# A third dense head from the fifth chunk on, with rings of dense units and the dense marks made ahead of the index rows

**Trace summary.** The page is one execution under the profiler, slowest core; times in us unless marked ns, Lnnn a source line. Parts: engine busy times, 40 slices in busy tenths (PEclk is TensorE's granted clock), DMA queues, the critical chain, the costliest instruction groups (busy, mean ns, idle before and its releaser), DMA issues.

```text
span 5378.4 us, 65538 instructions
## 1 busy us (share of the span) xinstructions
PE 3517.8 (65%) x15800; PEld 2195.5 (41%) x15800; DVE 3580.8 (67%) x12857; ACT 2956.7 (55%) x7782; POOL 3849.6 (72%) x3654
## 2 busy tenths in 40 slices
PE   4234455557768857677778857677778746567656
PEld 2122233334445434444445534344445534344445
DVE  5687768887887687767777687767877755412211
ACT  4357545665564465575574565575575534434443
POOL 0377777777766677777777677777777777777774
PEclk6555565568868868868878868868878968878766
DMA  5244334342332343242242343242242212212111
GB/s 124 69 118 126 97 93 113 101 117 76 94 92 77 97 116 89 85 125 73 86 115 77 95 119 90 85 120 80 82 118 68 65 55 67 62 57 67 58 52 30
DMA packets 219534, 474.57 MB, mean 88 GB/s; under 512 B 76996, under 2 KB 89988, under 8 KB 218116
## 3 DMA queue, kind: packets, MB, share of 16 engines
q0 software_dynamic: 116736, 239.31, 15.8%
q1 hardware_dynamic: 102422, 231.08, 15.8%
HBM read 450.06 MB, written 20.05 MB: 87 GB/s over the span
## 4 chain that ended last, share of the span: by engine, by line
DVE 30%; POOL 23%; PE 17%; issue 15%; ACT 13%; DMA 2%; DVEq 1%; SPq 1%; POOLq 0%; ACTq 0%
POOL rows L692 23%; ACT rows L843 7%; DVE arena L1072 4%; PE small L1594 4%; DVE arena L1061 2%; DVE arena L1055 2%; PE acc L1492 2%; DVE hot_f L1243 2%; PE s_bank L1504 2%; DVE e_ring L1082 2%; PE wide L1562 2%; DVE rows L1325 1%; PE wide L1429 1%; PE wide L1571 1%; DVE arena L1046 1%
## 5 line engine op out<-in xcount | busy, mean ns | idle before, releaser
L692 POOL DMA_INDIRECT rows<-in_tables,row_i x3648 | 3849.2, 1055 | 1470.4 <-issue 1468.3
L843 ACT ACTIVATE rows<-rows,weight 128x128 f32<-128x128 f32 x3648 | 1088.5, 389 | 307.3 <-DMA rows<-in_tables,row_i 307.0
L1504 PE MATMUL s_bank<-turned_parts,select 128*128 128x384 bf16 x1920 | 487.8, 369 | 303.9 <-ACT e_ring L787 302.9
L1594 PE MATMUL small<-rows,ident 128*128 128x128 f32 x3648 | 645.6, 351 | 45.7 <-DVE rows L1325 45.2
L1594 PEld LDWEIGHTS small<-rows,ident 128*128 128x128 f32 x3648 | 629.8, 267 | 74.5 <-issue 73.3
L1492 PE MATMUL acc<-e_ring,t_ring 128*128 128x384 f32 x1280 | 614.0, 565 | 9.7 <-issue 8.5
L1325 DVE TENSOR_TENSOR rows<-rows 128x1024 f32<-128x1024 f32 x228 | 277.8, 1218 | 488.8 <-ACT rows L843 488.5
L1571 PE MATMUL wide<-ident,prob 128*128 128x128 f32 x1440 | 280.9, 340 | 487.3 <-ACT prob L829 486.7
L1562 PE MATMUL wide<-k_t,q_t 64*128 64x512 f32 (+3 forms) x960 | 465.3, 604 | 105.1 <-issue 99.7
L1082 DVE SCALAR_TENSOR_TENSOR e_ring<-m_bank,e_ring 128x384 f32<-128x384 f32 x640 | 351.5, 549 | 229.5 <-PE m_bank L1515 97.1
L1515 PE MATMUL m_bank<-turned_parts,select 128*128 128x384 bf16 x640 | 233.2, 364 | 398.4 <-DVE e_ring L1082 397.1
(11 more groups left out here) (180 smaller groups left out, 5517.6 us busy)
## 6 DMA issues: line engine op xcount, KB each, us to landing
b_ring<-bc_rows SPq DMA_DIRECT2D x192, 384.0 KB
c_ring<-bc_rows SPq DMA_DIRECT2D x192, 384.0 KB
rows<-in_tables,row_i POOLq DMA_INDIRECT x3648
t_ring<-in_dense_tables SPq DMA_DIRECT2D x160, 256.0 KB
bc_rows<-bc_f SPq DMA_DIRECT2D x48, 384.0 KB
arena<-in_x SPq DMA_DIRECT2D x11, 1024.0 KB, 11.7
arena<-in_x SPq DMA_DIRECT2D x3, 896.0 KB
out<-out_s SPq DMA_DIRECT2D x36, 32.0 KB
```

Of the source, the lines that this page charges most:

```text
L692: nc.gpsimd.indirect_dma_start(rows[:, i % SLOTS, j, :], None, tables, bass.IndirectOffsetOnAxis(ap=row_i[:, g % AHEAD, at:at + 1], axis=0 ...
L843: last = nc.scalar.mul(rows[:, at, j, :], rows[:, at, j, :], weight[:, g % AHEAD, h, j:j + 1])
L1504: mm = nc.tensor.matmul(s_bank[:, 0:CH], select[:, c, :], turned_parts[:, n % 2, d, i, :], start=(i == 0), stop=(i == 2))
L1594: mm = nc.tensor.matmul(small[:, 0:ROW], ident[:], rows[:, slot(g, h), j, :], start=(j == 0), stop=(j == FOLDED - 1))
```

**Starting point.**

| | before |
|---|---|
| median of 3 runs | 5380.41 us (5377.17 to 5383.56) |
| profiled execution | 5380.23 us, span 5378.4 us |
| GpSimd (POOL) busy | 3849.6 us, 72% |
| VectorE (DVE) busy | 3580.8 us, 67% |
| TensorE (PE) busy | 3517.8 us, 65% |
| ScalarE (ACT) busy | 2956.7 us, 55% |
| mean granted TensorE clock | 0.749 |

**Task.**

```python
def _pk(x, Wq_pk, pk_keys):
    q = (x @ Wq_pk).reshape(b, n, P, HEADS, DIM_KEY).transpose(2, 0, 1, 3, 4)
    sim = jnp.einsum('pbnhd,pkhd->pbnhk', q, pk_keys)
    scores, idx = jax.lax.top_k(sim, PK_TOPK)
    ...
    score = (scores[0][..., :, None] + scores[1][..., None, :]).reshape(b, n, HEADS, PK_TOPK * PK_TOPK)
    final_scores, pk_idx = jax.lax.top_k(score, FINAL_TOPK)
    final_indices = jnp.take_along_axis(index, pk_idx, axis=-1)
    final_scores = jax.nn.softmax(final_scores, axis=-1)
    return (final_scores, final_indices)
...
k = jnp.einsum('bnhk,bnhkd->bnhd', kv_scores, keys_table[ind])
v = jnp.einsum('bnhk,bnhkd->bnhd', kv_scores, values_table[ind])
sim = jnp.einsum('bihd,bjhd->bhij', q, k)
...
attn = jax.nn.softmax(sim, axis=-1)
out = jnp.einsum('bhij,bjhd->bhid', attn, v)
```

**Patch.** The dense heads become a function of the chunk: none in chunks 0 and 1, heads 0 and 4 in chunks 2 and 3, heads 0, 4 and 7 from chunk 4 on. With that 20 dense units become 28, and 228 gathers become 204. The buffers by parity of the chunk become rings of units (five for the prepared parts, four for the sums). To make room, the scan is done in place in a ring of four (the buffers for its result are gone), the look-ahead of index rows goes from 6 tiles to 5, and the table ring from two parts of 4 to three of 2 (128 KB each). In a tile's ranking the dense pieces come ahead of the index rows, and the dense pieces are no longer held back by the look-ahead.

```diff
-DENSE_HEADS = (3, 7)
+THIRD_FROM = 4
+DENSE_HEADS = (0, 4, 7)
+TURNED_SLOTS = 5
+ACC_SLOTS = 4
...
-AHEAD = 6
+AHEAD = 5
 SLOTS = 3
-TABLE_SLOTS = 2
-TABLE_PART = 4
+TABLE_SLOTS = 3
+TABLE_PART = 2
...
+def dense_heads(n):
+
+    return () if n < DENSE_FROM else DENSE_HEADS[:2] if n < THIRD_FROM else DENSE_HEADS
...
-    dense = [(COUNTS, 0), (PARTS, 0)] + [(what, d) for d in range(2) for what in (MARK, RANKS)]
-    return halves + pairs + rows + (dense if dense_tile(g) else []) + [(SOFTMAX, 0)]
+    dense = [(COUNTS, 0), (PARTS, 0)] + [(what, d) for d in range(len(dense_heads(g // 3)))
+                                       for what in (MARK, RANKS)]
+    return halves + pairs + (dense if dense_tile(g) else []) + rows + [(SOFTMAX, 0)]
...
+        summed_units = sum(x is not None for x in DENSE[:max(0, k - 2)]) // KEY_CHUNKS
         if k < len(DENSE):
-            units = len(DENSE_HEADS) * KEY_CHUNKS + DENSE_LAG
-            n = DENSE_FROM + k // units
-            left = units - k % units
-            steps = 12 * n + 3 - step
+            n = next(n for n in range(DENSE_FROM, ALL_CHUNKS) if k < DENSE_ENDS[n])
+            left = DENSE_ENDS[n] - k
+            steps = 12 * n + 2 - step
             if prepared >= 3 * n + 3 and steps <= DENSE_LEAD:
                 quota = min(left, max(-(-left // max(1, steps)), DENSE_LEAST))
                 dense = [("d", x) for x in range(k, k + quota)]
                 k += quota
-        todo = [("prepare", t) for t in unprepared]
+        todo = []
+        if unprepared and max(UNIT_AT[unprepared[0] // 3, h] for h in dense_heads(unprepared[0] // 3)
+                              ) - TURNED_SLOTS < summed_units:
+            todo.append(("prepare", unprepared.pop(0)))
...
-            if piece[0] >= COMPARE and step < 4 * (t - AHEAD) + 4:
+            if piece[0] in (COMPARE, ADD_UP, SOFTMAX) and step < 4 * (t - AHEAD) + 4:
                 break
...
-        lam_r, v_r, z_r, hs_r, cy_r = ring(0, 3), ring(3, 3), ring(6, 2), ring(8, 2), ring(10, CY_SLOTS)
+        lam_r, v_r, z_r, cy_r = ring(0, 3), ring(3, V_SLOTS), ring(7, 2), ring(9, CY_SLOTS)
...
-                    ring_free(dve, cy_ready, u - 1)
-                    nc.vector.tensor_tensor_scan(hs_r[u % 2], lam_r[u % 3], v_r[u % 3], start,
+                    nc.vector.tensor_tensor_scan(v_r[u % V_SLOTS], lam_r[u % 3], v_r[u % V_SLOTS], start,
                                                  ALU.mult, ALU.add).then_inc(scanned, 1)
...
-                for i in range(8):
+                for i in range(4 * len(dense_heads(g // 3))):
```

More of the change, by code:

```diff
@@ L40 @@
 CY_SLOTS = 3
+V_SLOTS = 4
 HEADS = 8
@@ L74 @@
  MARK, RANKS, SOFTMAX) = range(17)
+def dense_heads(n):
+    return () if n < DENSE_FROM else DENSE_HEADS[:2] if n < THIRD_FROM else DENSE_HEADS
 def dense_tile(g):
-    return g // 3 >= DENSE_FROM
+    return len(dense_heads(g // 3)) > 0
 def dense_head(g, h):
-    return dense_tile(g) and h in DENSE_HEADS
+    return h in dense_heads(g // 3)
 def gather_heads(g):
@@ L92, in row_groups @@
 def row_groups(g):
[L94 to L98, removed]
+    cuts = (-1, *dense_heads(g // 3), HEADS)
+    spans = [tuple(range(a + 1, b)) for a, b in zip(cuts, cuts[1:])]
+    return [heads[i:i + GROUP] for heads in spans for i in range(0, len(heads), GROUP)]
 def rank_pieces(g):
@@ L114 @@
 GROUP_AT = {key: i for i, key in enumerate((g, h[0]) for g in range(ALL_TILES) for h in row_groups(g))}
-DENSE_UNITS = [(n, d) for n in range(DENSE_FROM, ALL_CHUNKS) for d in range(len(DENSE_HEADS))]
+DENSE_UNITS = [(n, h) for n in range(ALL_CHUNKS) for h in dense_heads(n)]
+UNIT_AT = {key: i for i, key in enumerate(DENSE_UNITS)}
 DENSE_TICKS = len(DENSE_UNITS) * KEY_CHUNKS
 DENSE_LAG = 3
-DENSE = []
-for _k in range(DENSE_TICKS):
-    DENSE += [_k] + [None] * DENSE_LAG * ((_k + 1) % (len(DENSE_HEADS) * KEY_CHUNKS) == 0)
+DENSE, DENSE_ENDS = [], {}
+for _n in range(DENSE_FROM, ALL_CHUNKS):
+    for _h in dense_heads(_n):
+        DENSE += range(UNIT_AT[_n, _h] * KEY_CHUNKS, (UNIT_AT[_n, _h] + 1) * KEY_CHUNKS)
+    DENSE += [None] * DENSE_LAG
+    DENSE_ENDS[_n] = len(DENSE)
 SCAN = []
@@ L207, in make_plan @@
             pieces.append(ranks.pop(0))
-        unprepared = [t for t, piece in pieces if piece == (RANKS, 1)]
+        unprepared += [t for t, piece in pieces if piece == (RANKS, len(dense_heads(t // 3)) - 1)]
         if s == 0 and g:
@@ L385, in program @@
         carry = sb("carry", [P, PAIRS])
-        arena = sb("arena", [P, 13 * CH])
+        arena = sb("arena", [P, 12 * CH])
         x2 = arena[:, 0:64 * VARS].rearrange("p (t v) -> p t v", v=VARS)
@@ L419, in program @@
         weight = sb("weight", [P, AHEAD, HEADS, TOP])
[L420 to L425, removed]
+        apart = sb("apart", [P, len(DENSE_HEADS), 2, KEYS])
+        flags = sb("flags", [P, len(DENSE_HEADS), CANDS])
+        taken = sb("taken", [P, len(DENSE_HEADS), TOP])
+        depth = sb("depth", [P, len(DENSE_HEADS), 2, TOP, 2], U16)
+        top_of = sb("top_of", [P, len(DENSE_HEADS), 2, TOP, 2], U16)
+        natural = sb("natural", [P, len(DENSE_HEADS), 4, 2, KEYS], BF16)
         rows = sb("rows", [P, SLOTS, TOP, ROW])
@@ L442, in program @@
         out_s = sb("out_s", [P, DIM])
-        turned_parts = sb("turned_parts", [P, 2, 2, 4, CH], BF16)
+        turned_parts = sb("turned_parts", [P, TURNED_SLOTS, 4, CH], BF16)
         e_ring = sb("e_ring", [P, E_SLOTS, CH])
         t_ring = sb("t_ring", [P, TABLE_SLOTS, TABLE_PART, ROW])
-        acc_t = sb("acc_t", [P, 2, 2, CH])
+        acc_t = sb("acc_t", [P, ACC_SLOTS, CH])
         rows_flat = rows[:].rearrange("p h j r -> p (h j r)")
@@ L640, in dense_tick @@
                     sync.dma_start(t_ring[:, part % TABLE_SLOTS, :, :],
-                                   dense_tables[DENSE_UNITS[unit][1], :, q * TABLE_PART:(q + 1) * TABLE_PART, :]
+                                   dense_tables[DENSE_HEADS.index(DENSE_UNITS[unit][1]), :, q * TABLE_PART:(q + 1) * TABLE_PART, :]
                                    ).then_inc(table_in[part % TABLE_SLOTS], 16)
@@ L773, in acc_copy @@
                 if k is not None and k % KEY_CHUNKS == KEY_CHUNKS - 1:
-                    n, d = DENSE_UNITS[k // KEY_CHUNKS]
+                    unit = k // KEY_CHUNKS
                     act.wait_ge(summed, k + 1)
[L776 to L779, removed]
+                    if unit >= ACC_SLOTS:
+                        n, h = DENSE_UNITS[unit - ACC_SLOTS]
+                        act.wait_ge(small_use.filled, small_use.after(("kv", 3 * n + 2, h)))
+                    nc.scalar.copy(acc_t[:, unit % ACC_SLOTS, :], acc[:, 0:CH]).then_inc(acc_copied, 1)
             def dense_tick(x):
@@ L811, in prepare @@
             def prepare(g):
-                n = g // 3
                 full(("prepare", g))
-                if n >= DENSE_FROM + 2:
-                    act.wait_ge(summed, 2 * KEY_CHUNKS * (n - DENSE_FROM - 1))
+                units = [UNIT_AT[g // 3, h] for h in dense_heads(g // 3)]
+                ring_free(act, summed, KEY_CHUNKS * (units[-1] - TURNED_SLOTS + 1))
                 lo = g % 3 * P
-                nc.scalar.copy(turned_parts[:, n % 2, :, :, lo:lo + P].rearrange("p d a t -> p (d a) t"),
-                               wide_flat[:, 0:8 * P].rearrange("p (a t) -> p a t", t=P)
-                               ).then_inc(wide_use.drained, 1)
+                for i, unit in enumerate(units):
+                    last = nc.scalar.copy(turned_parts[:, unit % TURNED_SLOTS, :, lo:lo + P],
+                                          wide[:, i, :].rearrange("p (a t) -> p a t", t=P))
+                last.then_inc(wide_use.drained, 1)
             def exponentials(g):
@@ L966, in _ @@
             setting(nc.vector.tensor_copy(key_of[:], place))
-            for d in range(2):
+            for d in range(len(DENSE_HEADS)):
                 setting(nc.vector.tensor_scalar(depth[:, d, 1, :, :],
@@ L1044, in scan_tick @@
                     dve.wait_ge(b_in[u // 2 % 2], 16 * (u // 4 + 1))
-                    ring_free(dve, scanned, u - 2)
-                    nc.vector.tensor_tensor(v_r[u % 3], b_ring[:, u // 2 % 2, u % 2, :], u_t[:, n % 2, :],
+                    ring_free(dve, cy_ready, u - V_SLOTS + 1)
+                    nc.vector.tensor_tensor(v_r[u % V_SLOTS], b_ring[:, u // 2 % 2, u % 2, :], u_t[:, n % 2, :],
                                             ALU.mult).then_inc(bu_ready, 1)
@@ L1051, in scan_tick @@
                     dve.wait_ge(scanned, u + 1)
-                    nc.vector.tensor_copy(carry[:, p:p + 1], hs_r[u % 2][:, CH - 1:CH]).then_inc(carried, 1)
+                    nc.vector.tensor_copy(carry[:, p:p + 1], v_r[u % V_SLOTS][:, CH - 1:CH]).then_inc(carried, 1)
                     dve.wait_ge(c_in[u // 2 % 2], 16 * (u // 4 + 1))
                     ring_free(dve, y_summed, u - CY_SLOTS + 1)
-                    nc.vector.tensor_tensor(cy_r[u % CY_SLOTS], hs_r[u % 2], c_ring[:, u // 2 % 2, u % 2, :], ALU.mult
```

(56 more changed lines are left out.)

**Predicted.** GpSimd was taken to bound the kernel; 384 fewer DMAs would save 522 us, leaving 4858 us. With only part gained in the middle, 112 + 170 = 282 us, it forecast 5100 us, 4930 to 5280 in 8 of 10 cases.

**Outcome.** Slower: a run takes 2.7% more time than it did.

| | before | changed |
|---|---|---|
| median | 5379.42 us (4 runs) | 5524.65 us (5515.82 to 5526.07, 4 runs) |
| ratio | | 1.0266, 95% interval 1.0248 to 1.0283 |
| profiled execution's span | 5378.4 us | 5522.3 us |

The change made the kernel 145 us slower. The forecast was 5100 us.

A forecast was written before the change was run, and what follows sets the result against it.

The forecast's parts named there:

- GpSimd bounds the kernel.: Whole kernel: 3648 indirect DMAs at 1.36 us are 4960 us of the span; 384 fewer save 522 us while GpSimd limits.
- The middle gets only part of the gain: Middle of the run: TensorE needs about 31 us a step against GpSimd's 27.2; 62 steps save 1.8 us each, 112 us.
- The dense marks ahead of the rows, the smaller table parts and the scan in place [...] should be worth little.: Rest of the change: these parts move work off no limit and should be worth little; no size in us given.
- Late in the run GpSimd stays the limit, 5 us less a step: Once the scan is done: TensorE needs 26 us a step, GpSimd stays the limit; 34 steps save 5 us each, 170 us.
- The way to the other side: Dense ticks, about ten a step, wait on ScalarE and VectorE; steps stretch to 36 us, kernel 5450 us; slower: 0.11.

**Why the prediction was wrong.**

It forecast 5100 us and faster, and the kernel took 5524.65 us, 2.7% slower (ratio 1.0266, interval 1.0248 to 1.0283).

**Main cause.** In chunks 4 to 8, where the recurrence's scan still runs, the gathers did not set the pace. Taking gathers away brought nothing there, and the added ticks (a tick is one round of a dense head through TensorE, ScalarE and VectorE) lengthened what does set it. The number that shows it: in the changed kernel with two dense heads, and 15 of 16 DMAs of one more head left out with nothing in their place, these chunks took 2063.4 us; with the DMAs in, 2063.2 us. With that head made dense they took 2244.5 us: 160 more ticks, 181 us, 1.1 us a tick. Chunk 3, into which the first of these ticks fall, became 31 us longer, and chunks 9 to 11 gave back 139, so the third head costs 72 us in all. The other half of the loss, 74 us, is not the third head: the changed kernel with two dense heads still took 5452.34 us.

**"GpSimd bounds the kernel."** This step failed. It was argued from occupancy: 1.36 us per DMA times 3648 is 4960 us of the span. In chunks 4 to 8 GpSimd was indeed occupied for 98% of the time (1541.9 us busy and 1442 gaps of 0.30 us in 2019 us), but the chain that ended last ran elsewhere. It tells the two stretches apart. Its shares by line in the kernel before, in chunks 4 to 8 and then in chunks 9 to 11:

```profile
by line: issue 11.7%; ACT rows L843 10.3%; POOL rows L692 6.2%; PE small L1594 6.0%; DVE arena L1072 4.1%; PE acc L1492 3.7%; DVE e_ring L1082 3.5%; PE s_bank L1504 3.3%; PE wide L1562 3.1%; DVE hot_f L1243 2.3%; PE wide L1571 2.2%; DVE are
by line: POOL rows L692 75.0%; issue 22.8%; ACT rows L843 0.4%; PE small L1594 0.3%; PE wide L1571 0.3%; ACT prob L829 0.2%; DMA rows<-in_tables,row_i 0.2%; POOLq L542 0.2%; PE wide L1562 0.2%; DVE nmax L1330 0.1%; POOLq L324 0.1%; ACT vals
```

Behind the scan up to 98% of the chain is GpSimd's gathers and the gaps between them. In chunks 4 to 8 the gathers are 6.2%, their gaps at most the 11.7% of "issue", and the rest runs through ScalarE, VectorE and TensorE in turn. The kernel with two dense heads, in which leaving out the DMAs brought nothing, had GpSimd occupied for 97% of these chunks. The page before hinted at it for the whole span: GpSimd held 23% of the chain, VectorE 30%.

**"The middle gets only part of the gain": a step as long as the busiest engine needs, 31 us.** This step failed too, and by the wrong sign. It took a step's length as the largest of the engines' busy times, TensorE's 31 us, and forecast 1.8 us less a step. Measured over chunks 4 to 8 a step went from 33.7 to 2244.5 / 60 = 37.4 us, with TensorE busy for 28.6 us of it and VectorE for 27.5. TensorE's busy time was even sized too high: the row sums that go with the third head's gathers were left out of the sum (1440 matmuls and 229.7 us in these chunks before, 1200 and 167.1 us after). What is missing in the sum is waiting between engines that work through fixed orders. A piece of it in the changed kernel, ScalarE's timeline:

```profile
3955.76 0.49 ACT L802 ACTIVATE e_ring<-s_bank 128x384 f32<-128x384 f32 x1 [1.86 <-PE s_bank L1521]
3956.15 4.76 ACT L858 ACTIVATE rows<-rows,weight 128x128 f32<-128x128 f32 x16
3960.82 0.47 ACT L802 ACTIVATE e_ring<-s_bank 128x384 f32<-128x384 f32 x1
...
3966.34 4.78 ACT L858 ACTIVATE rows<-rows,weight 128x128 f32<-128x128 f32 x16
3971.02 0.47 ACT L802 ACTIVATE e_ring<-s_bank 128x384 f32<-128x384 f32 x1
```

and TensorE's, at the end of it:

```profile
3969.03 0.81 PE L1509 MATMUL acc<-e_ring,t_ring 128*128 128x384 f32 x2
3971.64 0.65 PE L1521 MATMUL s_bank<-turned_parts,select 128*128 128x384 bf16 x3 [1.80 <-ACT e_ring L802]
```

A tick's exponential stands behind 16 row scalings of 4.8 us, TensorE stands still for it for 1.80 us, since the program lets it write the next tick's scores into the one bank only then, and at other times ScalarE waits for TensorE, 1.86 us in the first of its lines. The Trainium skill says the same of the queues: "TensorE: Matmul & The Clock Gate", section "Architectural detail: the array is 16× 32×32, not 1× 128×128", calls ScalarE's and VectorE's strictly first in, first out; the 4.76 us ahead of the 0.47 us agree.

**What a tick pays for is open.** Every tick goes round TensorE, ScalarE and VectorE, and no one link that was tried holds the 1.1 us. The exponential moved ahead of the scalings brought 22 us of the 181 in chunks 4 to 8, two of three score matmuls left out of all ticks 7 us, the third head's mask left out 25 us, and the third head's matmuls cut to 8 columns nothing (2246.7 us); with the score matmuls left out or the head's matmuls cut, TensorE's granted clock fell as well, from 0.82 to 0.77 and 0.74. Paths of nearly the same length would look like this; that was not shown. Another rival stands untried: the third head's ticks were packed 11 to a step into nine steps of a chunk, and no run spread them over more steps. Only whole ticks left out, as with two dense heads, brought the 181 us back.

**"The dense marks ahead of the rows, the smaller table parts and the scan in place [...] should be worth little."** Half wrong. Table parts put back to two of 4 changed nothing (5456.99 against 5452.34 us). But the choice of heads and their deadline, which the prediction put at nothing without a word, did: heads 3 and 7 in place of 0 and 4, whose ticks may end a step later, brought 47 us (5404.94 us). With heads 0 and 4, chunk 2's ticks were packed 13 and 14 to a step in place of 11 and 12, and later chunks used nine steps in place of ten. That run did not tell the place of the heads from the packing. Some 28 us are left, and the trace points at the marks ahead of the rows: the tokens of the next sequence slipped into the step that loads it, TensorE waits 9.5 us for x in chunk 2 and in chunk 5, and these two chunks are 21 and 16 us longer than before. That was read from plan and trace, not tried; nor were the scan in place and the shorter look-ahead tried by themselves. The prediction looked at what each part adds on its engine, and not at what it does to the plan.

**Late in the run GpSimd stays the limit, 5 us less a step: the size nearly right, the reason only in part.** Chunks 9 to 11 took 942.1 us in place of 1088.8, 4.2 us less a step over 35 steps. With the third head in these chunks alone the kernel took 5343.78 us, ratio 0.9941 (0.9924 to 0.9959), against 5452.34 us without it. But GpSimd did not stay the limit. In the changed kernel the chain through these chunks is no longer that of the gathers, which fell from 75.0% to 10.2%:

```profile
by line: ACT rows L858 11.2%; POOL rows L707 10.2%; PE acc L1509 9.5%; PE s_bank L1521 9.4%; issue 8.9%; PE small L1610 8.0%; PE small L1594 6.4%; PE wide L1578 5.5%; PE wide L1587 4.8%; PE m_bank L1531 2.7%; DVE e_ring L1096 2.5%; ACT e_ri
```

And with two of the three score matmuls left out of every tick, these chunks took 908.9 us, 33 us less: there TensorE's time counts.

**The way to the other side** was named: steps of 36 us under ten ticks each, and a time of 5450 us. It was the better forecast. In chunks 4 to 8 the nine steps of a chunk with ticks took 38.1 us on average and the others 35.4; with two dense heads, 34.0 and 35.6. Its 70 us of loss are close to the third head's 72; the 74 us from the rest of the change it did not name.

**What to carry to other kernels.**

An engine that is occupied for 98% of a stretch need not be its limit: follow the chain that ended last by stretches, and where another path is as long, work taken off the engine can buy nothing, as here, until that path is shorter too. A trade that pays in one stage can lose in another, so it should be made stage by stage; here the third head pays only behind the scan. In a kernel whose order is fixed ahead, a moved piece moves everything that shares its slots: compare the plan before and after, for bunched work and for loads that now stand right ahead of their use.

**What was not expected of the hardware.**

TensorE spared is not always time won. When the third head's matmuls were cut to a few columns, the same 1200 row sums of chunks 4 to 8 became slower; by shape, first the changed kernel and then the cut one:

```profile
L1610 PE MATMUL small<-rows,ident 128*128 128x128 f32 x1200 | 167.1, 299 | 3.8 <-DVE rows L1342 3.8
```

```profile
L1613 PE MATMUL small<-rows,ident 128*128 128x128 f32 x1200 | 197.2, 334 | 4.2 <-DVE rows L1342 4.0 <-issue 0.2
```

The granted clock of the stretch, which goes between its two levels of 1.2 and 2.4 GHz, fell from 0.82 to 0.74, and TensorE's busy time only from 1718.65 to 1671.40 us. The Trainium skill ("TensorE: Matmul & The Clock Gate", section "What's actually happening") says that the gate follows how busy TensorE has been lately; the trace agrees, with a clock that fell as work was taken out. Not every piece of work showed in it: with only the third head's mask left out, TensorE was busy for 1694.75 us and the clock stayed at 0.82.
